# Wv loaded by halves of output columns, with other x tiles behind its pieces, block 0's query rows 320 apart, and a last store in five pieces

## What was changed

Wv is loaded in eight pieces of two row chunks by 512 output columns (before: one row chunk by 1024). TensorE turns tiles 0 and 1 first, multiplies them piece by piece, the first half of the output columns before the second, and takes tile 2's halves behind them. SyncE issues x tiles 0 and 1 at once and tiles 2, 3, 4 and 5 behind Wv's pieces 0, 2, 4 and 6. Statistics of tiles 6 and 7 are taken one by one, the first wait on GpSimd's loads of Wq moves by one group, and ScalarE takes tile 1 before the bias copy. Q0's chunks lie 320 elements apart instead of 257; 257 columns are still read. The last output is worked on in five pieces, the last two of 256 columns, with one semaphore for each of the two loads.

```diff
--- before.py
+++ after.py
@@ -59,9 +59,12 @@
            for u in range(units_before(c), units_before(c + 1)) if u % 4 == 3}
...
 
-GROUPS = [(i,) for i in range(6)] + [(i, i + 1) for i in range(6, NT, 2)]
-STAT_AFTER = {1: 5, 2: 6, 3: 7, 5: 8}
-STAT_AFTER.update({i: i // 2 + 6 for i in range(6, NT - 6, 2)})
+GROUPS = [(i,) for i in range(8)] + [(i, i + 1) for i in range(8, NT, 2)]
+STAT_AFTER = {0: (5,), 2: (6,), 3: (7,), 4: (8,), 5: (9,)}
+STAT_AFTER.update({i: (i // 2 + 7,) for i in range(6, NT - 6, 2)})
+
+
+PIECES = ((0, 0, 512), (0, 512, 512), (1, 0, 512), (1, 512, 256), (1, 768, 256))
 
 
 def sub_step(b, k):
@@ -109,7 +112,7 @@
     xnT = at("xnT", [128, NT * D], BF16, base + 65536)
 
     ring = at("ring", [128, LEAD * 512], F32, RB)
-    Q0 = at("Q0", [128, 8 * 257], BF16, RB + 32768)
+    Q0 = at("Q0", [128, 8 * 320], BF16, RB + 32768)
     Qb = at("Qb", [128, 2 * 2048], BF16, RB + 40960)
     fin = at("fin", [128, 2 * D], F32, RB + 40960)
     run = at("run", [128, 512], F32, RB + 49152)
@@ -191,6 +194,7 @@
     dump = at("dump", [128, D], U8, SB + 2912)
 
     V3 = V[:].rearrange("p (t f) -> p t f", t=NT)
+    Wv3 = Wv[:].rearrange("p (c f) -> p c f", c=8)
     xnT4 = xnT[:].rearrange("p (t c s) -> p t c s", t=NT, c=8)
     Q03 = Q0[:].rearrange("p (c q) -> p c q", c=8)
     Qb4 = Qb[:].rearrange("p (a c q) -> p a c q", a=2, c=8)
@@ -291,7 +295,7 @@
         v_l = sem("v_l")
         a_O = sem("a_O")
         st_out = sem("st_out")
-        ld_fin = sem("ld_fin")
+        ld_fin = [sem(f"ld_fin{q}") for q in range(2)]
         t_fin = sem("t_fin")
         v_fin = sem("v_fin")
         st_fin = sem("st_fin")
@@ -327,13 +331,14 @@
                 sy.dma_start(s_xnb[i * 128:(i + 1) * 128, :],
                              xnb[:, (i % 4) * D:(i % 4 + 1) * D]).then_inc(st_xnb[i % 4], 16)
 
-            for i in range(4):
+            load_x(0)
+            load_x(1)
+            for i, k in ((2, 0), (3, 2), (4, 4)):
+                sy.wait_ge(ld_wv[k], 16)
                 load_x(i)
-            sy.wait_ge(ld_wv[4], 16)
-            load_x(4)
             sy.wait_ge(ld_wv[6], 16)
+            load_x(5)
             store_xn(0)
-            load_x(5)
             sy.dma_start(bqc[:], bqc_h).then_inc(ld_c, 16)
             sy.dma_start(bkc[:], bkc_h).then_inc(ld_c, 16)
             sy.dma_start(ident[:], idm_h).then_inc(ld_c, 16)
@@ -415,15 +420,13 @@
             sy.wait_ge(t_S, NP)
             sy.wait_ge(st_y[0], 16 * 20)
             sy.wait_ge(st_y[1], 16 * 19)
-            sy.dma_start(fin[:, 0:D], out_h[S - 256:S - 128, :]).then_inc(ld_fin, 16)
-            sy.dma_start(fin[:, D:2 * D], out_h[S - 128:S, :]).then_inc(ld_fin, 16)
-            for n in range(4):
-                q, h = divmod(n, 2)
+            sy.dma_start(fin[:, 0:D], out_h[S - 256:S - 128, :]).then_inc(ld_fin[0], 16)
+            sy.dma_start(fin[:, D:2 * D], out_h[S - 128:S, :]).then_inc(ld_fin[1], 16)
+            for n, (q, o, w) in enumerate(PIECES):
                 sy.wait_ge(v_fin, n + 1)
-                sy.dma_start(out_h[S - 256 + q * 128:S - 128 + q * 128,
-                                   h * 512:(h + 1) * 512],
-                             fin[:, n * 512:(n + 1) * 512]).then_inc(st_fin, 16)
-            sy.wait_ge(st_fin, 64)
+                sy.dma_start(out_h[S - 256 + q * 128:S - 128 + q * 128, o:o + w],
+                             fin[:, q * D + o:q * D + o + w]).then_inc(st_fin, 16)
+            sy.wait_ge(st_fin, 16 * len(PIECES))
 
         @blk.gpsimd
         def _(g):
@@ -434,8 +437,10 @@
                             wh[k * 128:(k + 1) * 128, :]).then_inc(ld_wqk, 16)
 
             def load_wv(k):
-                g.dma_start(Wv[:, k * D:(k + 1) * D],
-                            wv_h[k * 128:(k + 1) * 128, :]).then_inc(ld_wv[k], 16)
+                h, m = divmod(k, 4)
+                g.dma_start(Wv3[:, 2 * m:2 * m + 2, h * 512:(h + 1) * 512],
+                            wv_h[m * 256:(m + 1) * 256, h * 512:(h + 1) * 512].rearrange(
+                                "(c p) f -> p c f", c=2)).then_inc(ld_wv[k], 16)
 
             g.memset(oneb, 1.0).then_inc(p_one, 1)
             for k in range(8):
@@ -445,12 +450,12 @@
                 cs = slice(ts[0], ts[-1] + 1)
                 g.tensor_tensor(nmr[:, cs], nmean[:, cs], rstd[:, cs],
                                 op=Alu.mult).then_inc(p_nmr, 1)
-                if k >= 6:
-                    load_wqk(k - 6)
-                if k >= 16:
-                    if k == 16:
+                if k >= 7:
+                    load_wqk(k - 7)
+                if k >= 17:
+                    if k == 17:
                         g.wait_ge(v_gx, 1)
-                    load_wqk(k - 3)
+                    load_wqk(k - 4)
             g.tensor_scalar(rs1[:], rstd[:], 1.0, 1.0, op0=Alu.mult,
                             op1=Alu.add).then_inc(p_rs1, 1)
 
@@ -642,8 +647,8 @@
                 v.wait_ge(t_V, i + 1)
                 v.tensor_tensor(V[:, i * D:(i + 1) * D], pV[i % 3][:], bvb[:],
                                 op=Alu.add).then_inc(v_V, 1)
-                if i in STAT_AFTER:
-                    stat(STAT_AFTER[i])
+                for k in STAT_AFTER.get(i, ()):
+                    stat(k)
                 if i == 8:
                     v.wait_ge(ld_gx, 32)
                     v.tensor_tensor(gx[:], gx[:], g0x[:], op=Alu.subtract).then_inc(v_gx, 1)
@@ -938,15 +943,12 @@
                 if c in ROUTE_AT:
                     route(ROUTE_AT[c])
 
-            v.wait_ge(ld_fin, 32)
-            for n in range(4):
-                q, h = divmod(n, 2)
-                v.wait_ge(t_fin, max(n, 1))
-                if n == 0:
-                    v.wait_ge(v_l, NB)
-                v.scalar_tensor_tensor(fin[:, n * 512:(n + 1) * 512],
-                                       pO[q][:, h * 512:(h + 1) * 512], linv[:, q:q + 1],
-                                       fin[:, n * 512:(n + 1) * 512],
+            v.wait_ge(v_l, NB)
+            for n, (q, o, w) in enumerate(PIECES):
+                v.wait_ge(t_fin, (1, 1, 2, 3, 3)[n])
+                v.wait_ge(ld_fin[q], 16)
+                f = fin[:, q * D + o:q * D + o + w]
+                v.scalar_tensor_tensor(f, pO[q][:, o:o + w], linv[:, q:q + 1], f,
                                        op0=Alu.mult, op1=Alu.add).then_inc(v_fin, 1)
 
         @blk.scalar
@@ -969,10 +971,10 @@
                              scale=-0.5).then_inc(a_rstd, 1)
 
             def norm(i):
-                if i < 6:
+                if i < 8:
                     a.wait_ge(p_nmr, i + 1)
                 elif i % 2 == 0:
-                    a.wait_ge(p_nmr, i // 2 + 4)
+                    a.wait_ge(p_nmr, i // 2 + 5)
                 if i >= 4:
                     a.wait_ge(t_tp, i - 3)
                     a.wait_ge(st_xnb[i % 4], 16 * (i // 4))
@@ -990,16 +992,16 @@
 
             small(0)
             norm(0)
+            small(1)
+            norm(1)
+            keep(0)
+            keep(1)
             a.wait_ge(t_bv, 1)
             a.copy(bvb[:], pS[:]).then_inc(a_bv, 1)
-            keep(0)
-            small(1)
-            norm(1)
             small(2)
-            keep(1)
             norm(2)
+            keep(2)
             small(3)
-            keep(2)
             norm(3)
             keep(3)
             small(4)
@@ -1013,9 +1015,10 @@
                     small(6)
                     norm(6)
                 if i == 6:
+                    small(7)
                     norm(7)
                 if i >= 6 and i % 2 == 0 and i + 2 < NT:
-                    small(i // 2 + 4)
+                    small(i // 2 + 5)
                 if i >= 6 and i + 2 < NT:
                     norm(i + 2)
 
@@ -1156,41 +1159,40 @@
 
             pX = [pO[0], pO[1], pS]
 
-            def vmm(i, dc):
-                for h in range(2):
+            def vmm(i, dc, hs=(0, 1)):
+                for h in hs:
                     mm = t.matmul(pX[i % 3][:, h * 512:(h + 1) * 512], xnT4[:, i, dc, :],
                                   Wv[:, dc * D + h * 512:dc * D + (h + 1) * 512],
                                   start=(dc == 0), stop=(dc == 7))
                 return mm
 
             turn(0)
-            t.wait_ge(a_xnT, 1)
-            for dc in range(3):
-                t.wait_ge(ld_wv[dc], 16)
-                vmm(0, dc)
             turn(1)
-            t.wait_ge(ld_wv[3], 16)
-            vmm(0, 3)
-            t.wait_ge(a_xnT, 2)
-            for dc in range(4):
-                if dc == 2:
+            for i in range(2):
+                t.wait_ge(a_xnT, i + 1)
+                for dc in range(4):
+                    if i == 0 and dc % 2 == 0:
+                        t.wait_ge(ld_wv[dc // 2], 16)
+                    vmm(i, dc, (0,))
+            for k in range(2, 8):
+                t.wait_ge(ld_wv[k], 16)
+                h, m = divmod(k, 4)
+                for i in range(2):
```

(32 more changed lines are left out.)

## What the kernel has to compute

```python
xn = layernorm(x)                                  # rows of 1024, eps 1e-5
Q, K, V = xn @ Wq.T + bq, xn @ Wk.T + bk, xn @ Wv.T + bv
attn = softmax(Q @ K.T / 32)
e = argmax(xn @ gate_w.T)                          # one of 8 experts for each row
out = x + attn @ V + xn + xn @ expert_w[e].T
```

## Where the time went without the edit

| what | us |
|---|---|
| median of three executions | 1363.0 |
| profiled execution, its own time | 1361.4 |
| its span (slowest core, 3; others from 1355.5) | 1359.8 |
| TensorE busy | 1330.5 (98%) |
| VectorE busy | 886.3 (65%) |
| ScalarE busy | 573.3 (42%) |
| GpSimd busy | 440.6 (32%) |
| granted TensorE clock of the core | 0.998 |

### One profiled run, no edit

The page is one execution under the profiler, slowest core; times in us unless marked ns, Lnnn a source line. Parts: engine busy times, 40 slices in busy tenths (PEclk is TensorE's granted clock), DMA queues, the critical chain, the costliest instruction groups (busy, mean ns, idle before and its releaser), DMA issues.

```text
span 1359.8 us, 24667 instructions; the slowest of 8 cores (1355.5 to 1359.8 us)
## 1 busy us (share of the span) xinstructions
PE 1330.5 (98%) x8750; PEld 818.6 (60%) x8750; DVE 886.3 (65%) x1378; ACT 573.3 (42%) x767; POOL 440.6 (32%) x395
## 2 busy tenths in 40 slices
PE   6999999999999999999999999999999999999998
PEld 3455444467666666666666666666666666666653
DVE  3798688767788887878878643645454454545363
ACT  4666233434443443434434243434344343434342
POOL 1011000002543545435443424333433333343431
PEclk9999999999999999999999999999999999999999
DMA  9997668852567767876653234555645564555546
GB/s 222 280 251 181 167 194 228 256 169 79 130 135 164 148 134 138 156 162 141 137 106 74 82 66 80 117 86 138 113 94 84 139 135 92 113 84 122 79 62 132
DMA packets 59051, 185.99 MB, mean 137 GB/s; under 512 B 15569, under 2 KB 15953, under 8 KB 56338
## 3 DMA queue, kind: packets, MB, share of 16 engines
q0 software_dynamic: 28768, 86.29, 38.5%
q1 hardware_dynamic: 25984, 83.40, 19.1%
q10 hardware_dynamic: 4178, 14.72, 3.0%
HBM read 202.70 MB, written 87.29 MB: 213 GB/s over the span
## 4 chain that ended last, share of the span: by engine, by line
PE 88%; DVE 3%; DMA 3%; DVEq 2%; issue 1%; ACT 1%; ACTq 0%; POOL 0%; SPq 0%; POOLq 0%
PE pO L1279 29%; PE pS L1262 29%; PE pE L1330 10%; PE pO L1243 5%; PE pO L1161 5%; PE pS L1243 3%; PE pS L1161 2%; PE pO L1219 2%; PE pO L1262 1%; PE pE L1322 1%; DVEq L699 1%; DMA Wv<-wvT 1%; DMA xin<-x 1%; DVE run L700 1%; DMA fin<-out 1%
## 5 line engine op out<-in xcount | busy, mean ns | idle before, releaser
L1279 PE MATMUL pO<-V,ring 128*128 128x512 bf16 x2016 | 476.0, 379 | 2.7 <-ACT stag L1098 2.5
L1262 PE MATMUL pS<-Qb,xnT 128*128 128x256 bf16 x3840 | 458.2, 273 | 2.8 <-DVE run L700 1.9
L1262 PEld LDWEIGHTS pS<-Qb,xnT 128*128 128x128 bf16 x3840 | 374.6, 98 | 94.2 <-issue 5.3
L700 DVE TENSOR_TENSOR run<-run,pS 128x512 f32<-128x512 f32 x225 | 154.7, 688 | 319.4 <-ACT ring L1117 312.1
L1117 ACT COPY ring<-pS 128x512 f32<-128x512 f32 x240 | 140.7, 586 | 462.7 <-PE pS L1262 448.2
L1279 PEld LDWEIGHTS pO<-V,ring 128*128 128x128 bf16 x2016 | 195.5, 98 | 199.3 <-issue 6.9
L622 DVE SCALAR_TENSOR_TENSOR dump<-px,nmean,G 128x1024 uint8<-128x1024 f32 x192 | 258.8, 1348 | 23.9 <-DMA px<-x 4.9
L774 DVE TENSOR_TENSOR ring<-ring,pM 128x1024 f32<-128x1024 f32 x128 | 155.2, 1214 | 3.1 <-issue 3.0
L514 POOL DMA_INDIRECT We<-s_W,widx x78 | 86.9, 1114 | 216.3 <-PE pE L1330 144.5
L1129 ACT ACTIVATE ring<-ring,cst_s 128x1024 bf16<-128x1024 f32 x128 | 147.6, 1154 | 5.6 <-DVE ring L774 5.5
L1330 PE MATMUL pE<-We,xgT 128*128 128x512 bf16 x624 | 147.4, 379 | 0.0
(11 more groups left out here) (159 smaller groups left out, 986.6 us busy)
## 6 DMA issues: line engine op xcount, KB each, us to landing
px<-x SPq DMA_DIRECT2D x64, 512.0 KB, 5.2
xin<-x SPq DMA_DIRECT2D x32, 512.0 KB, 6.6
s_W<-ewp POOLq DMA_DIRECT2D x32, 512.0 KB, 8.5
out<-px SPq DMA_DIRECT2D x32, 512.0 KB, 5.8
out<-stag POOLq DMA_DIRECT2D x30, 512.0 KB, 7.1
s_xnb<-xnb SPq DMA_DIRECT2D x32, 256.0 KB, 5.2
s_Q<-Qst ACTq DMA_DIRECT2D x14, 512.0 KB, 6.7
Qb<-s_Q ACTq DMA_DIRECT2D x14, 512.0 KB, 5.5
```

The lines of the kernel that those rows point to most:

```text
L700: v.tensor_tensor(rn, rn, ps, op=Alu.max).then_inc(v_max, 1)
L1262: mm = t.matmul(out, xnT4[:, 2 * k + kt, dc, :], rows[:, dc, :], start=(dc == 0), stop=(dc == 7))
L1279: mm = t.matmul(pO[q][:, h * 512:(h + 1) * 512], ptile(c, kt, q), V3[:, 2 * k + kt, h * 512:(h + 1) * 512], start=(k + kt == 0), stop=(k = ...
```

## Forecast, written ahead of the run

TensorE was taken to bound the kernel nearly everywhere, so only its idle or slow time could be won: 1.3 (start) + 0.8 (block 0) + 0.4 (end) = 2.5 us, from 1363.0 to about 1360.5 us, range 1357 to 1364.

## Measured

About level: a run takes 0.24% more time than it did.

The changed kernel takes 1365.9 us (median of eleven executions) where the kernel before takes 1363.0 us (eleven executions beside it): 1.0024 times as long, with a 95% interval of 1.0015 to 1.0033. It is slower. On eight cores some executions are up to a fifth longer whatever the kernel, and the ratio and all that follows leave these out. The profiled execution has a span of 1363.7 us on its slowest core (number 5) against 1359.8 us.

What follows compares the result with a forecast made beforehand.

Steps and rivals of the forecast that it cites:

- Wv lands earlier, tile 3 some 3 us earlier: At the start: with two x tiles less ahead of it Wv lands earlier, so tile 3 starts some 3 us earlier.
- most of the gain is not kept: At 45 to 60 us: DMA engines are full, TensorE's 1.14 us wait at 61.45 grows; about 1.3 us kept.
- Block 0: Its 257-column matmuls: distance 320 may end 2.1 us of excess; 0.8 us counted, nothing if odd width is the reason.
- The end: Last output: the last VectorE piece becomes half as wide, the first no longer waits for both loads; 0.4 us.
- The opposing case: Wv's half-long runs: transfers a quarter longer, Wv some 4 us later, kernel about 1365 us; chance of slower 0.12.

## Review

### Why the prediction was wrong

The prediction was 1360.5 us, 2.5 us faster; the kernel became 2.9 us slower, outside the range of 1357 to 1364. The main cause lies in the first 60 us. Wv's last pieces land up to 2.8 us later, so tile 3 starts 2.1 us later, and the statistics of tiles 6 and 7, taken one by one, add about 1.2 us between tile 3 and the stage after V. That stage starts 3.3 us later in the mean of the cores (146.0 to 149.3 us) and 4.4 us later on the latest core.

- **The step that failed: "Wv lands earlier, tile 3 some 3 us earlier".** It was said that with two x tiles less ahead of it Wv would land earlier. That was true of its first half only: the fourth of eight pieces was there at 16.0 us instead of 18.1, the eighth at 27.3 us instead of 24.5, and tile 3 started 2.1 us later. Two things hold the last pieces back. First, x tiles 2, 3 and 4 were not taken away but moved between Wv's pieces; with that alone in the kernel before, the eighth piece came at 26.2 us. Second, halves of output columns make Wv's packets half as large (about 1 KB in place of 2 KB). While x loaded beside it, Wv's queue moved about as many packets as before and so half the bytes (0.13 MB instead of 0.27 from 5 to 10 us). Short runs alone in the kernel before moved tile 3 by 1.2 us; in the new order with x early, long runs brought it from 31.8 to 30.0 us.
- **The way from 30.6 to 32.6 us at tile 3.** The new order with long runs and early x has 30.0 us, so the order by halves, with ScalarE's new start, gains 0.6 us of the 3 us forecast. Short runs then cost 1.9 us, and late x (tile 2's statistics at 20.2 us, not 11.6) another 0.8 us.
- **A cost that was not in the sum.** The diff also takes the statistics of tiles 6 and 7 one by one. That adds a round of two small ScalarE operations and one on GpSimd to a chain that TensorE already waits for, and moves every later normalisation. Alone in the kernel before it made the next stage start 1.7 us later, 1.4 us of it on a core by 50 us; taken out of the changed kernel it gave back 0.9 us. The prediction has no term for it, though the waits of 0.3 to 0.6 us on ScalarE between 37 and 48 us in the kernel before are the sign that this chain had no slack.
- **The half clock.** TensorE waited 2.82 us for tile 2 on the slowest core, and six of eight cores were then granted half their clock for a time (eight matmuls in 3.17 us, not 1.89). With spare matmuls in the wait the clock stayed at full; tile 3 came 0.8 us and the next stage 0.4 us earlier. The prediction had no term for it.
- **The step "most of the gain is not kept" was right in kind.** It was read from a DMA share of 1.04 at 45 to 60 us and an x tile that took 12.93 us to land. In the kernel with long runs and early x, which has tile 3 at 30.0 us, an x tile took 14.54 us, TensorE waited 2.75 us until 64.4 (core 3), and the next stage started at 149.1 us all the same. What part of that x tile's delay comes from the single statistics, which issue it 1.4 us later (46.55, not 45.18), and what from DMA being fuller, was not separated.
- **Block 0: 0.8 us forecast, 0.3 us found where VectorE does not hold it up.** 32 matmuls of 257 columns went from 3.75 to 3.69 us with the distance of 320, while 32 of 256 take 3.49. The odd distance was a quarter of the excess; what stays is there with the even distance. Four cores need 30.9 to 31.0 us for the block and one 31.1, where 31.2 were needed; the three others wait 0.5 to 1.2 us for VectorE once and need 31.4 to 32.1, so that the mean of the eight is 31.3 us and nothing is gained. In the changed kernel with the pairs put back all eight cores need 30.9 to 31.0 us: that is the 0.3.
- **The end: 0.4 us forecast, none found.** Two pieces of 256 columns took 0.88 us on VectorE where one of 512 took 0.74, and both wait for the same last matmul. On the cores where the loads of the output had held VectorE up, that wait went. From the start of the last matmul to the end of the span it is 4.5 to 7.6 us over the cores, before 4.4 to 7.6.
- **The opposing case was right in kind.** It said that runs half as long would bring Wv later, and gave 1365 us. It supposed a quarter more transfer time and Wv 4 us later. The packets' time for a byte grew by 11 to 13%, the bytes moved with Wv alone at work hardly fell (0.83 to 0.82 MB in 5 us), and short runs moved Wv's last piece by 0.7 us and, in the new order, by 1.9. The first piece fell behind by 2.3 us while x loaded beside it; single statistics and late x made up the rest of the loss. That its 1365 us nearly met the 1365.9 is in part luck.

The parts do not add up by themselves, and this is shown, not argued: late x cost 0.8 us at tile 3 in the changed kernel and 4.4 us in the kernel before. In the kernel before, short runs alone and single statistics alone moved the next stage by 1.2 and 1.7 us, together nearly the 3.3 us lost; taken out of the changed kernel they gave back less, as the next wait took over. Putting any one part back left the time above that of before by its medians. How much of the total each part would give back alone is not settled, since the intervals in total time hold 1 for long runs, short runs and single statistics. ScalarE's new order at the start (tile 1 normalised ahead of tile 0's copy) was never changed alone either: with it and the single statistics kept, and Wv's load, TensorE's order and the early x tiles of before put back, tile 3 started at 34.5 us and the loss was as large (1.0020 of before), so what it costs beside either order stays open.

### What to carry to other kernels

Where two queues load side by side, price a change of a load's shape by its packets: here the queue with packets half as large kept its number of packets and lost half its bytes to the other queue, and its first piece came 2.3 us later. When a transfer is moved out of the way of another, ask where it goes: tiles put between Wv's pieces brought the fourth forward and held the eighth back. Read every line of a diff that touches a chain of small dependent operations: one more round of statistics cost as much as the load. And before a gain at the start is counted, look for the next wait whose end is set by supply: tile 3 was 0.6 us ahead in one kernel, and its next stage still started 3.1 us late, single statistics included.

### What the runs showed of the hardware

- With only that queue at work, packets of 1 KB written from f32 to bf16 added up to 113 us of packet time for a MB, those of 2 KB to 102 us (means of eight cores), 11% more, while the bytes moved in 5 us were 0.82 and 0.83 MB. The Trainium skill, "DMA: Bandwidth & Descriptors", section "Why small descriptors are slow (HBM only)", gives a fixed cost of about 3 cycles a packet beside one cycle for each 32 bytes. An estimate from that page for 1 KB against 2 KB is (32 + 3) / 32 over (64 + 3) / 64, or 4.5% more; it lies between the two measurements, and for these casting loads the measurements decide.
- With x tiles of 4 KB packets loading beside it, the same load moved 140 packets from 5 to 10 us with 2 KB each and 130 with 1 KB each (0.27 and 0.13 MB).
- Matmuls with moving rows of 257 columns took 117 ns each at a row distance of 514 bytes and 115 ns at 640 bytes (3.75 and 3.69 us for 32), those with 256 columns 109 ns (3.49 us for 32).
- A wait of 2.07 to 3.30 us near 22 us with another of 0.29 to 2.82 us shortly before it was followed by half the clock on six cores; on the two others, with one wait of 2.71 or 2.92 us alone, it stayed at 1.00. At 14 us sixteen matmuls took 6.00 us, 0.38 us each, with a recorded clock of 1.00, where twelve at 33.60 took 2.75 us, 0.23 us each: there the spacing of the matmuls tells more than the record. Why they were slow is open.
